# A two-layer cross-attention and FFN kernel: six output groups in fp32r parts, second parts shared by two engines, FFN loads and squares moved

## The edit

Six of the eight tiles of Wo are split as the query tiles are. ScalarE writes the turned outputs as a first fp32r part, VectorE makes their second part, and TensorE makes the group in three passes, two before the turns of the step and one behind them. The second half of the second parts of q3 to q7 is made by GpSimd. The slot of a split Wo tile is released when its second part is made. Of the FFN chunks eight are loaded in or before the loop and four behind it; five squares stay in the loop and seven stand in the FFN. The second attention gets four buffers for its weights in place of two, and some of TensorE's work there changes its order. The two small loads for the experts' ranks move ahead by some tiles.

```diff
-SPLIT = [t for t in TILES if t[0] in "qkv" and t not in WHOLE]
+UNSPLIT = WHOLE + [("o", NKV - 2), ("o", NKV - 1)]
+SPLIT = [t for t in TILES if t not in UNSPLIT]
 M = {t: n for n, t in enumerate(SPLIT)}
+
+BY_POOL = [(M["q", g], 1) for g in range(3, NKV)]
+BY_DVE = [(m, half) for m in range(len(SPLIT)) for half in range(2) if (m, half) not in BY_POOL]
...
-        oT = sb("oT", [P, 2, G, S])
+        with nc.sbuf_tensor("oT", [P, 2, G, S], F32) as oT:
+            pass
+        oT_hi, oT_lo = sb("oT_hi", [P, 2, G, S], F32R), sb("oT_lo", [P, G, S], F32R)
...
-        prob1 = [prob[:, n] for n in range(2)]
+        prob1 = [t[:, n] for t in (prob, qT) for n in range(2)]
...
-        LOADS_OF_STEP = [1, 1, 1, 1, 2, 2, 2, 1]
-        CHECKS_OF_STEP = [0, 1, 1, 1, 1, 1, 2, 1]
+        LOADS_OF_STEP = [1, 1, 1, 0, 1, 1, 1, 1]
+        CHECKS_OF_STEP = [0, 0, 0, 1, 1, 1, 2, 0]
+        CHECKS_OF_CHUNK = [1, 2, 2, 1]
...
-        AHEAD = [[1, 2], [3, 4]] + [[m] for m in range(5, len(SPLIT))]
-        AHEAD += [[]] * (NKV - len(AHEAD))
-
-        EARLY = [1, 1, 0, 0, 0, 0, 0, 0]
+        EARLY = {0: [("q", 2)], 1: [("o", 0), ("q", 3)], 2: [("o", 1)]}
+        AHEAD = {0: [("k", 1)], 1: [("v", 1)], 2: [("q", 4)]}
+        for g in range(3, NKV - 1):
+            EARLY[g], AHEAD[g] = [("o", g - 1)] + [("q", g + 2)] * (g + 2 < NKV), []
+        EARLY[NKV - 1], AHEAD[NKV - 1] = [], []
+
+        def lo_came(engine, m, half):
+
+            if (m, half) in BY_POOL:
+                engine.wait_ge(split_lo_pool, BY_POOL.index((m, half)) + 1)
+            else:
+                engine.wait_ge(split_lo, BY_DVE.index((m, half)) + 1)
...
-                    sp.wait_ge(split_lo, 2 * (M[before] + 1))
+                    for half in range(2):
+                        lo_came(sp, M[before], half)
...
-                if TILES[n] == ("o", NKV - 3):
-
+                if TILES[n] == ("q", NKV - 2):
+                    sp.wait_ge(tile_used, AT["v", 1] + 1)
...
+            sp.wait_ge(w_in["down"][len(CHUNKS) - 1], 16)
...
+            def second_half(m):
+
+                n, half = AT[SPLIT[m]], HALVES[1]
+                pool.wait_ge(split_hi, 2 * m + 2)
+                nc.gpsimd.tensor_tensor(split[1][:, m % 2, half], tile_at(n)[:, half], split[0][:, m % 2, half].bitcast(F32), ALU.subtract).then_inc(split_lo_pool, 1)
...
+                for kind, i in EARLY[g] + AHEAD[g]:
+                    if (kind, i) in M and (M[kind, i], 1) in BY_POOL:
+                        second_half(M[kind, i])
...
+                if g == NKV - 1:
+                    pool.wait_ge(tile_used, AT["o", NKV - 3] + 1)
                 feed_forward_weights(LOADS_OF_STEP[g])
             rstd_of(1)
+            feed_forward_weights(len(LOADS) - loaded[0])
...
-                nc.scalar.activation(oT[:, g % 2], heads_of(ot_ps), ACT.Copy).then_inc(ot_out, 1)
+                nc.scalar.activation((oT_hi if ("o", g) in M else oT)[:, g % 2], heads_of(ot_ps), ACT.Copy).then_inc(ot_out, 1)
...
-                for m in AHEAD[g][0:EARLY[g]]:
-                    first_part(m)
+                for t in EARLY[g][0:1]:
+                    first_part(M[t])
                 if g == 2:
                     turned_out(R["k", 1])
                     values_out(1)
+                for t in EARLY[g][1:]:
+                    first_part(M[t])
                 if g + 1 < NKV:
                     turned_out(R["q", g + 1])
-                for m in AHEAD[g][EARLY[g]:]:
-                    first_part(m)
-
-                if g + 2 < NKV:
+                outputs_out(g)
+                if g + 1 < NKV:
                     softmax(g + 1)
-                outputs_out(g)
-                if g + 2 == NKV:
-                    softmax(g + 1)
+                for t in AHEAD[g]:
+                    first_part(M[t])
                 for _ in range(CHECKS_OF_STEP[g]):
                     sum_squares(checked[0])
                     checked[0] += 1
...
-                        for n in range(checked[0] + c, checked[0] + c + 1):
-                            sum_squares(n)
+                        for _ in range(CHECKS_OF_CHUNK[c]):
+                            sum_squares(checked[0])
+                            checked[0] += 1
                     silu_of(ffn, c)
                     if c:
                         hidden_hi(ffn, c - 1)
+                if not ffn.general:
+                    sum_squares(checked[0])
                 hidden_hi(ffn, len(CHUNKS) - 1)
...
+            def outputs_lo(g):
+
+                if ("o", g) in M:
+                    dve.wait_ge(ot_out, g + 1)
+                    if g:
+                        dve.wait_ge(tile_used, AT["o", g - 1] + 1)
+                    nc.vector.tensor_tensor(oT_lo[:], heads_of(ot_ps), oT_hi[:, g % 2].bitcast(F32), ALU.subtract).then_inc(oT_lo_out, 1)
...
+                    second_part(M["o", 0])
                     rotate(R["k", 1])
-                for m in AHEAD[g][0:1]:
-                    second_part(m)
+                for t in EARLY[g][0 if g != 1 else 1:]:
+                    second_part(M[t])
+                outputs_lo(g)
                 if g + 1 < NKV:
                     mask(g + 1)
-                for m in AHEAD[g][1:]:
-                    second_part(m)
+                for t in AHEAD[g]:
...
-            merged(0)
             for c in range(1, LAST):
                 hidden_rows(fast, c)
+                if c == 1:
+                    merged(0)
                 hidden_lo(fast, c - 1)
...
-                if u >= 2:
-                    dve.wait_ge(p1_tr, u - 1)
-                nc.vector.tensor_tensor(prob1[u % 2], scores, top1[:, u % 2, :].unsqueeze(2).to_broadcast([P, NP, P]), ALU.subtract).then_inc(s1_shifted, 1)
+                if u >= 4:
+                    dve.wait_ge(p1_tr, u - 3)
+                nc.vector.tensor_tensor(prob1[u % 4], scores, top1[:, u % 2, :].unsqueeze(2).to_broadcast([P, NP, P]), ALU.subtract).then_inc(s1_shifted, 1)
...
+                    pe.wait_ge(oT_lo_out, min(g, NKV - 2))
...
+            def output_split(g, second):
+
+                m = M["o", g]
+                hi, lo = [part[:, m % 2, :].rearrange("p (k n) -> p k n", k=G) for part in split]
+                if not second:
+                    pe.wait_ge(ot_out, g + 1)
+                    for h in range(G):
+                        if h % 2 == 0:
+                            pe.wait_ge(split_hi, 2 * m + h // 2 + 1)
+                        nc.tensor.matmul(y_ps, oT_hi[:, g % 2, h, :], hi[:, h, :], start=False, stop=False)
+                    pe.wait_ge(oT_lo_out, g + 1)
+                    for h in range(G):
+                        nc.tensor.matmul(y_ps, oT_lo[:, h, :], hi[:, h, :], start=False, stop=False)
+                else:
+                    for h in range(G):
+                        if h % 2 == 0:
+                            lo_came(pe, m, h // 2)
+                        last = nc.tensor.matmul(y_ps, oT_hi[:, g % 2, h, :], lo[:, h, :], start=False, stop=False)
+                    last.then_inc(tile_used, 1)
...
-                    output(g - 1, range(0, G - 1))
+                    output_split(g - 1, False)
                 if g + 1 < NKV:
                     turn(R["q", g + 1])
                 turn_outputs(g)
-                if g:
+                if 0 < g < NKV - 1:
+                    output_split(g - 1, True)
+                if g == NKV - 1:
                     output(g - 1, range(G - 1, G))
...
+                contract(ffn, len(CHUNKS) - 2)
                 if not ffn.general:
                     flag_of_all()
-                contract(ffn, len(CHUNKS) - 2)
...
+                keys1(0)
                 queries1(0)
-                keys1(0)
...
+                turn_weights(4)
                 group_outputs(0)
-                turn_weights(4)
                 turn_weights(5)
                 pe.wait_ge(s1_shifted, 5)
                 merge(3, [0])
                 turn_weights(6)
-                turn_weights(7)
                 merge(3, [1])
-                group_outputs(1)
-
                 pe.wait_ge(s1_shifted, H1)
                 pe.wait_ge(x_done, 2)
                 nc.tensor.matmul(y1_ps, ident[:], x, start=True, stop=False)
+                turn_weights(7)
+                group_outputs(1)
```

More of the change, by code:

```diff
@@ L116, in build @@
         cs, w_exp = sb("cs", [P, 2, RT]), sb("w_exp", [P, RT])
-        bias1 = sb("bias1", [P, D])
+        bias1 = o_sb[:].rearrange("p b h c -> p (b h c)")
         slot = lambda n: ring[:, n % RING, :]
@@ L166, in build @@
         w_in = {n: [sem(f"{n}_in{c}") for c in range(len(CHUNKS))] for n in ("gate", "up", "down")}
-        (consts, step, counted, tile_used, split_hi, split_lo, ctx_hi, ctx_lo, ln_stat, ln_aggr, ln_eps, ln_rstd, ln_xn, x_tr, x_full, x_out, x_lo,
+        (consts, step, counted, tile_used, split_hi, split_lo, split_lo_pool, oT_lo_out, ctx_hi, ctx_lo, ln_stat, ln_aggr, ln_eps, ln_rstd, ln_xn, x_tr, x_full, x_out, x_lo,
```

(21 more changed lines are left out.)

## The computation

```python
x = x + L0_xattn(layernorm(x), ctx, ctx, mask, Wq, Wk, Wv, Wo)   # x: (8, 128, 512)
#   q = x @ Wq (512 -> 32 heads x 128), k, v = ctx @ Wk, Wv (512 -> 8 heads x 128), rotary on q and k
#   w = softmax(where(mask, 30 * tanh(q.k * 0.0884 / 30), -1e30)); return (w @ v) @ Wo   # 4096 -> 512
x = x + L0_ffn(layernorm(x), gate_t, up_t, down_t, gate_s, up_s, down_s)
#   integers -1, 0, 1 as weights, one scale per row: (silu(x @ gate.T) * (x @ up.T)) @ down.T, 512 -> 1792 -> 512
x = x + L1_xattn(layernorm(x), ctx, mask, ...)   # attention over channels, 4 patches x 8 heads of 8, gelu, Wo
x = x + L1_ffn(layernorm(x), W, bias, A, Bf, coeffs, scales)
#   x @ W.T + bias + sum_e coeffs_e scales_e (x @ A_e.T) @ Bf_e.T   # 16 experts of rank 16
return x
```

## Baseline

| | |
|---|---|
| median of 3 runs | 195.7 us |
| the profiled execution: its own time, its span | 192.53 us, 190.6 us (core 3) |
| spans of the eight cores | 173.0 to 190.6 us |
| mean granted clock of TensorE | cores 0 and 1: 0.987 and 0.962; the others 0.813 to 0.824 |
| TensorE busy | 172.8 us, 91% |
| VectorE, ScalarE, GpSimd busy | 92.5, 86.9 and 25.0 us |
| moved by DMA | 37.54 MB |
| chain of waits by engine | PE 75%, DMA 12%, DVE 7%, ACT 2% |

### One profiled run, no edit

How to read it: one execution, slowest core, us unless ns; L and a number is a source line. 1 busy time by engine, 2 the same in 40 slices (tenths; PEclk the granted TensorE clock), 3 DMA queues, 4 the chain that set the end, 5 groups by cost and what they waited for, 6 DMA issues and landing times.

```text
span 190.6 us, 2068 instructions; the slowest of 8 cores (173.0 to 190.6 us)
## 1 busy us (share of the span) xinstructions
PE 172.8 (91%) x734; PEld 114.2 (60%) x734; DVE 92.5 (49%) x161; ACT 86.9 (46%) x132; POOL 25.0 (13%) x43
## 2 busy tenths in 40 slices
PE   6789997999999999999999679999999997987890
PEld 6645465865865758566464344588898454744560
DVE  0265269677733717264460110443545739766521
ACT  2210194409816648291743905454745035685010
POOL 1200011024030120404026300300000200000000
PEclk9998888888888888888888678888888888888697
DMA  5799999999999843599999999870000000000001
GB/s 133 193 365 278 325 342 332 352 333 347 356 328 347 284 131 136 213 299 297 327 264 371 328 296 356 304 161 0 3 0 3 2 0 0 3 0 0 3 3 58
DMA packets 7867, 37.54 MB, mean 197 GB/s; under 512 B 1517, under 2 KB 1582, under 8 KB 4398
## 3 DMA queue, kind: packets, MB, share of 16 engines
q1 hardware_dynamic: 5982, 25.94, 41.7%
q0 software_dynamic: 1728, 11.01, 18.6%
q10 hardware_dynamic: 144, 0.43, 0.8%
HBM read 37.11 MB, written 0.26 MB: 196 GB/s over the span
## 4 chain that ended last, share of the span: by engine, by line
PE 75%; DMA 12%; DVE 7%; ACT 2%; issue 1%; POOL 0%; SPq 0%; DVEq 0%; POOLq 0%
PE bank L821 20%; PE bank L874 16%; DMA ring<-in_wo 8%; DMA ring<-in_wk 5%; PE bank L960 4%; PE bank L943 4%; PE pair L960 4%; PE bank L844 3%; PE pair L857 3%; PE bank L836 2%; PE bank L865 2%; PE bank L1054 2%; PE bank L928 2%; PE bank L1118 2%; DVE prob L749 1%
## 5 line engine op out<-in xcount | busy, mean ns | idle before, releaser
L874 PE MATMUL bank<-ring,oT 128*128 128x512 f32 x48 | 28.3, 730 | 2.1 <-DMA ring<-in_wo 2.1
L566 DVE TENSOR_TENSOR split_lo<-ring,split_hi 128x1024 fp32r<-128x1024 f32 x10 | 12.9, 1328 | 15.1 <-ACT split_hi L438 15.1
L874 PEld LDWEIGHTS bank<-ring,oT 128*128 128x128 f32 x48 | 10.3, 233 | 12.4 <-issue 11.7
L331 POOL TENSOR_TENSOR turned<-rope_a,rope_b 128x512 f32<-128x512 f32 x7 | 9.0, 1292 | 55.5 <-DVE rope_b L593 51.5
L397 ACT ACTIVATE qT<-bank 128x512 f32<-128x512 f32 x8 | 4.8, 595 | 24.5 <-PE bank L836 24.5
L566 DVE TENSOR_TENSOR split_lo<-deep,split_hi 128x1024 fp32r<-128x1024 f32 x8 | 9.4, 1221 | 10.9 <-ACT split_hi L438 10.9
L438 ACT ACTIVATE split_hi<-ring 128x1024 fp32r<-128x1024 f32 x10 | 10.0, 1049 | 8.4 <-DMA ring<-in_wq 8.1
L821 PE MATMUL bank<-split_hi,xnT_hi 128*128 128x512 f32 x28 | 11.8, 544 | 0.3 <-ACT split_hi L438 0.2
L322 POOL TENSOR_SCALAR rstd<-mv 128x1 f32<-128x1 f32 x4 | 1.2, 297 | 76.5 <-DVE mv L552 76.5
L857 PEld LDWEIGHTS pair<-v_aug,prob 128*128 128x128 f32 x64 | 9.9, 222 | 1.2 <-issue 0.6
L606 DVE TENSOR_TENSOR prob<-prob,allowed 128x512 f32<-128x512 f32 x8 | 5.5, 690 | 9.4 <-ACT prob L410 9.4
(11 more groups left out here) (175 smaller groups left out, 336.2 us busy)
## 6 DMA issues: line engine op xcount, KB each, us to landing
ring<-in_wo SPq DMA_DIRECT2D x6, 1024.0 KB, 13.8
ring<-in_wq SPq DMA_DIRECT2D x4, 1024.0 KB, 16.5
deep<-in_wq SPq DMA_DIRECT2D x3, 1024.0 KB, 17.8
gate<-in_gate POOLq DMA_DIRECT2D x3, 1024.0 KB, 11.5
up<-in_up POOLq DMA_DIRECT2D x3, 1024.0 KB, 11.4
down<-in_down POOLq DMA_DIRECT2D x3, 1024.0 KB, 12.3
deep<-in_wo SPq DMA_DIRECT2D x2, 1024.0 KB, 20.1
ring<-in_wk SPq DMA_DIRECT2D x2, 512.0 KB, 9.2
```

The lines of the kernel that those rows point to most:

```text
L331: nc.gpsimd.tensor_tensor(turned[:], rope_a[:], rope_b[:], ALU.add).then_inc(rope_add, 1)
L566: nc.vector.tensor_tensor(split[1][:, m % 2, half], tile_at(n)[:, half], split[0][:, m % 2, half].bitcast(F32), ALU.subtract).then_inc(spl ...
L874: last = nc.tensor.matmul(y_ps, oT[:, g % 2, h, :], w[:, h, :], start=False, stop=(g == NKV - 1 and h == G - 1))
```

## Forecast, written ahead of the run

TensorE was taken to bound the middle of the loop and loads its end. Terms: 195.7 - 6.3 (output groups) - 2.0 (late tile) + 3.0 (given back) - 0.5 (buffers) = 189.9 us; predicted 190.0, range 186.0 to 194.5 us.

## Measured

The kernel now needs 3.1% more time.

The changed kernel takes 199.21 us (median of 10 runs, 194.15 to 201.15) against 194.59 us for the kernel before (10 runs, 191.69 to 198.47): 1.031 times the time before, with a 95% interval of 1.017 to 1.045. It is slower by 3%, and whether by more than 2% the interval leaves open; faster by 3% was forecast.

The account below looks back on a forecast made before the run.

Parts of the forecast that it names:

- VectorE gets two subtractions and one of half the columns, less one given to GpSimd, about 7.5 us in a period of 9.5, so it fits: Later loop steps: VectorE's added subtractions, 1.3 us per full one, fit beside TensorE; 0.2 us given back in each of five.
- Six groups give 6.3 us: Loop's output groups: fp32r passes take 3.15 us where fp32 takes 4.20, saving 1.05 us in each of six.
- The late tile comes sooner, 2.0 us: End of loop: moved FFN loads and earlier freed slots bring the seventh output tile sooner, saving 2.0 us of TensorE idling.
- 1.0 us in the FFN: FFN: three more squares ahead of the last hidden parts cost 1.0 us.
- Four buffers give 0.5 us: Second attention: four buffers for its weights save 0.5 us.
- Strongest way to the other side: VectorE's chain ends after the softmax, 1.3 us in each of seven steps, about 199 us: Loop: every step waits for VectorE; with step one and FFN late, about 199 us; slower by over 1% had chance 0.07.

## Looking back

### Why the prediction was wrong

The change is slower because GpSimd and VectorE shut each other out. With the half tiles given back to VectorE and nothing else altered, the kernel fell by 7.2 us on cores of clock 0.81 (195.6 to 188.4 us) and by 6.6 us on cores of 0.93 and more (182.7 to 176.1), which is nearly the whole of what the change had added (7.0 and 7.6 us). With VectorE making everything and GpSimd doing a subtraction of the same size for nobody, it rose again by 9.4 and 9.3 us; so it is the overlap that costs, and not that GpSimd's half comes late. These two kernels ran on different chips; taken against the kernel before on its own chip, the rise is 8.7 and 8.2 us. The traces show the same: TensorE waited 2.5 to 7.7 us per core for VectorE's second parts of the output tiles in the changed kernel, 4.4 to 5.5 us beside the idle subtraction, and at most 0.4 us without either. The cost needs the split outputs as well: with whole output tiles the sharing cost nothing that can be seen on cores of 0.93 and more (175.1 us with it, 175.6 without).

- **"VectorE gets two subtractions and one of half the columns, less one given to GpSimd, about 7.5 us in a period of 9.5, so it fits."** This is the step that failed. The forecast put the cost of running beside GpSimd at nothing: its durations were those of a VectorE that subtracts with GpSimd mostly idle. Beside GpSimd's half the pair of subtractions takes 5.01 us; it takes 2.85 us where GpSimd makes only its sum, and 2.4 us alone. The one behind GpSimd's half takes 3.37 us, of which 2.2 are waiting. Giving away 1.2 us of work cost VectorE up to 2.2 us of standing still, just where TensorE waits for the output tile's second part. The Trainium skill, page "SBUF — State Buffer", section "SBUF: two separate sides", states this: VectorE and GpSimd share a pair of ports under an exclusive lock held for a whole instruction, and a VectorE instruction with two SBUF inputs needs it against a GpSimd one that reads SBUF. By that rule, the trace agrees: the ends lie 1.09, 2.21 and 1.08 us apart, and the normalisation with one operand in PSUM keeps its 0.69 us.
- **The clock behind a wait.** The prediction had no such term. After TensorE had waited 2.44 us, its granted clock fell from 0.81 to 0.5 (its level of 1.2 GHz), and a projection took 4.17 us in place of 3.15. On core 2 it fell from 1.00 to 0.50 behind a wait of 2.6 us, and the projection took 3.80 us; before the change it took 3.01 on a core whose clock stayed at 1.00. Two such steps of core 1 took 13.52 us each (VectorE's turns begin at 65.66, 79.18 and 92.70 us), against 10.52 before. Windows of the changed kernel, core 1:

```profile
core 1: us, PE busy (x) PEld busy (x) DVE busy (x) ACT busy (x) POOL busy (x), PEclk, DMA share, GB/s
66.00:74.00 8.00, 5.56 (x28) 4.26 (x27) 7.97 (x9) 2.85 (x4) 4.57 (x2) 0.81 0.52 174
74.00:77.00 3.00, 3.00 (x8) 2.01 (x7) 1.18 (x2) 1.94 (x3) 0.00 (x0) 0.51 0.50 161
```

- **"Six groups give 6.3 us."** In passes of fp32r the four heads do take 3.15 us in place of 4.20. But without the sharing a step took 10.16 us against 10.52, so 0.36 us of the 1.05 arrived, and on a core of high clock it took 9.49 us against 9.07, so nothing did. TensorE was no longer alone in the chain: a square of ScalarE of 1.99 us stands in it, ahead of the output tile's first part. The forecast had 6.7 us of ScalarE work in a step; its own rows give 5.7 us in a step (8.10 in 15) and 7.7 with the two copies, and 7.7 to 7.9 us in 10 were measured. That the square's place holds the step is read from the chain and was not tried. Without sharing, the kernel with split outputs took 176.1 us and the one with whole outputs 175.6 on cores of high clock, so there the split brings nothing; at 0.81 they took 188.4 and 193.6 us, a difference whose cause is not shown.
- **"The late tile comes sooner, 2.0 us."** The wait did go: 0 to 2.1 us by core before, none in the changed kernel, 0.3 us on one core with whole outputs. But a wait of 2.4 us that was not foreseen stands at the third step, in every kernel with the new order of ScalarE's queue: the first part of q4 behind the softmax. The diff shows it (that tile moved behind the softmax); the prediction has no term for it.
- **"1.0 us in the FFN."** It was 1.93 us (29.88 against 27.95). The last square ahead of the last hidden parts was seen; the flag's matmul, behind the third contraction with VectorE's last hidden parts waiting for its result, was not. With both put back the FFN took 27.94 us. That is at clock 0.81; on cores of high clock it went from 24.68 us to 27.04 to 29.89, and putting both back left it at 26.75 to 30.48, so most of the cost there has another cause, which stays open.
- **"Four buffers give 0.5 us."** No gain can be seen: from the end of the FFN to VectorE's last instruction it took 38.6 to 41.9 us on cores of clock 0.81, and 38.0 to 40.7 before. The buffers were not tried by themselves.
- **"Strongest way to the other side: VectorE's chain ends after the softmax, 1.3 us in each of seven steps, about 199 us."** The number was met (199.2) and the engine was right, but not the reason, so the number is luck. The waits are up to 2.6 us long and stand in one to four steps. Without sharing, VectorE's second parts stand in the chain of one step (2.78 us, from 68.37 us) and in none of the two behind it; it is late because it is held up.

The rest of the change, without split and without sharing, cost 0.5 us on cores of high clock (175.6 against 175.1) and 5.0 us at 0.81 (193.6 against 188.6). Known terms at 0.81 are 1.6 us in the FFN and the 2.4 us and slow projection in ScalarE's queue, less up to 2.1 us for the late tile; they do not add up to 5.0, and why the cost hardly shows at high clock is open. Squares were not moved behind the output tile's first part.

### What to carry to other kernels

Before work is moved from VectorE to GpSimd, ask whether both will read two operands from SBUF at the same time: if so, VectorE can pay for the moved piece in standing still, as here, where a 1.2 us subtraction cost it 2.2 us. It matters where another engine waits for VectorE next: with whole output tiles, where TensorE hardly did, the same sharing cost nothing that could be seen at high clock. Look for a row of the same instruction beside the other engine, not for its duration alone. When the bound moves off TensorE, price the queue order of the engine that feeds it in the step itself, as here ScalarE's squares and the q4 tile; an engine's share of busy time does not tell what stands in front of what in its queue.

### What the runs showed of the hardware that was not expected

VectorE and GpSimd subtractions of 128x1024 from SBUF take 1.21 us and 2.38 to 2.52 us alone, and up to 3.41 and 3.39 us beside each other; each ends as if it had begun when the other ended. A sum by GpSimd of 128x512 (1.27 us) holds a VectorE subtraction up as well (1.72 us). One wait of TensorE of 2.4 us was followed by a granted clock of 0.51 in the stretch from 74 to 77 us, in which TensorE was busy throughout; one of 2.6 us on a core of clock 1.00 by 0.50 from 71 to 73 us.

The granted clock of 0.81 comes by pairs of cores, not by dies: in the profiled run of the changed kernel cores 0, 1, 4 and 5 had 0.806 to 0.812 and cores 2, 3, 6 and 7 had 0.934 to 0.969. The Trainium skill, page "TensorE: Matmul & The Clock Gate", section "Seeing it yourself", tells of a limit at 13/16 that takes a whole die once three of its cores run dense matmuls. The level agrees with the records here (0.81); the extent does not, and the measurement decides. In a kernel with split outputs and no sharing the two kinds of cores lay 12.3 us apart (188.4 and 176.1 us); the largest effect of a single edit here was 9.4 us.
